# Loads of q and k as single steps of the timetable, and a timetable set anew, in a transformer layer on one core

**Profiler page.** The page is one execution under the profiler, slowest core; times in us unless marked ns, Lnnn a source line. Parts: engine busy times, 40 slices in busy tenths (PEclk is TensorE's granted clock), DMA queues, the critical chain, the costliest instruction groups (busy, mean ns, idle before and its releaser), DMA issues.

```text
span 2248.5 us, 74721 instructions
## 1 busy us (share of the span) xinstructions
PE 2035.6 (91%) x29954; PEld 1656.0 (74%) x29954; DVE 1674.7 (74%) x6555; ACT 1335.1 (59%) x2306; POOL 1174.0 (52%) x1097
## 2 busy tenths in 40 slices
PE   2889999999989999999999999999989999999985
PEld 0777777777777777777777877777777777777773
DVE  5577778777778877787777778877778787778662
ACT  3556555665656666566665656666556665656652
POOL 4555466544465544565554565645465555556330
PEclk9899999999999999999999999999999999999997
DMA  4766676565666565666565766565676566665621
GB/s 135 167 148 144 131 159 151 137 154 131 142 156 146 140 144 141 149 144 153 134 154 131 161 153 148 143 150 145 138 161 151 135 157 142 139 167 137 153 52 48
DMA packets 279810, 318.78 MB, mean 142 GB/s; under 512 B 160378, under 2 KB 252714, under 8 KB 260906
## 3 DMA queue, kind: packets, MB, share of 16 engines
q1 hardware_dynamic: 273322, 297.22, 57.7%
q0 software_dynamic: 6144, 16.79, 2.7%
HBM read 187.99 MB, written 125.85 MB: 140 GB/s over the span
## 4 chain that ended last, share of the span: by engine, by line
PE 68%; DVE 13%; issue 9%; ACT 4%; DMA 3%; POOL 2%; SPq 1%; DVEq 0%; POOLq 0%; ACTq 0%
PE ps L914 15%; PE ps L895 14%; PE ps L907 11%; PE ps L1029 8%; PE ps L956 7%; PE ps L1007 5%; PE ps L968 5%; DVE rq L815 4%; DVE mrows L740 3%; PE ps L983 3%; DVE parts L777 2%; ACT kparts L559 2%; POOL rq L537 1%; DVE ps L772 1%; DMA o_dram<-xrk 1%
## 5 line engine op out<-in xcount | busy, mean ns | idle before, releaser
L537 POOL TENSOR_TENSOR rq<-rq,mx 128x512 f32<-128x512 f32 x512 | 552.3, 1091 | 164.1 <-DVE mx L815 158.4
L815 DVE CUSTOM_DVE_ANT_0 rq<-ps,rq 128x128 f32<-128x128 f32 x2048 | 466.2, 283 | 30.8 <-PE ps L895 27.4
L627 ACT ACTIVATE rk<-ps 128x512 f32<-128x512 f32 x512 | 323.8, 650 | 252.8 <-PE ps L895 250.2
L500 POOL DMA_INDIRECT rows<-in_word,idt x128 | 154.4, 1206 | 515.3 <-DMA tyt<-in_types 286.5
L895 PE MATMUL ps<-ident,rk 128*128 128x128 f32 x2048 | 406.0, 278 | 0.0
L983 PE MATMUL ps<-kc,qs 96*128 96x128 bf16 x2048 | 380.5, 222 | 8.1 <-issue 5.1
L895 PE MATMUL ps<-ident,rq 128*128 128x128 f32 x2048 | 307.5, 275 | 17.0 <-ACT rk L627 11.4
L895 PEld LDWEIGHTS ps<-ident,rk 128*128 128x128 f32 x2048 | 294.0, 144 | 33.3 <-issue 29.4
L983 PEld LDWEIGHTS ps<-kc,qs 96*128 96x128 bf16 x2048 | 231.5, 114 | 70.5 <-issue 67.9
L895 PEld LDWEIGHTS ps<-ident,rq 128*128 128x128 f32 x2048 | 237.1, 141 | 54.9 <-POOL rq L537 34.5
L559 ACT ACTIVATE rq<-ps 128x512 f32<-128x512 f32 x384 | 206.2, 602 | 104.1 <-PE ps L956 103.9
(11 more groups left out here) (83 smaller groups left out, 3898.4 us busy)
## 6 DMA issues: line engine op xcount, KB each, us to landing
o_dram<-xrk SPq DMA_DIRECT2D x128, 256.0 KB, 4.0
k_dram<-parts SPq DMA_DIRECT2D x64, 384.0 KB, 2.5
kc_dram<-kparts SPq DMA_DIRECT2D x64, 384.0 KB, 2.7
ks<-k_dram SPq DMA_DIRECT2D x64, 384.0 KB
q_dram<-parts SPq DMA_DIRECT2D x64, 384.0 KB, 7.0
qs<-q_dram SPq DMA_DIRECT2D x64, 384.0 KB, 5.3
kc<-kc_dram SPq DMA_DIRECT2D x64, 384.0 KB, 10.0
ks<-k_dram SPq DMA_DIRECT2D x64, 256.0 KB
```

The lines of the kernel that those rows point to most:

```text
L500: gps.indirect_dma_start(rows[:, b * D:(b + 1) * D], None, word, bass.IndirectOffsetOnAxis(ap=idt[:, b:b + 1], axis=0)).then_inc(words_in, 16)
L537: gps.tensor_tensor(part, part, mx[:, GB * u:GB * (u + 1)].unsqueeze(2).broadcast_to([P, GB, S]), ALU.subtract).then_inc(centred, 1)
L627: nc.scalar.activation(pt5[:, u].rearrange("p x b y -> p b x y"), ps[bank][:, :].rearrange("p (b x y) -> p b x y", b=GB, y=2), ACT.Exp, sc ...
L815: ins = vec.tensor_tensor_reduce(out=rq3[:, n, :], in0=ps[bank][:, b * S:(b + 1) * S], in1=rq3[:, n, :], scale=1.0, scalar=LOWEST, op0=ALU ...
```

**Timings so far.**

| what | value |
|---|---|
| median of 3 runs | 2261.17 us (2252.32 to 2262.85) |
| profiled execution, time and span | 2250.37 us and 2248.5 us |
| granted TensorE clock, mean | 0.969 |
| busy TensorE matmul, VectorE, ScalarE, GpSimd | 91%, 74%, 59%, 52% |
| loads of kc, from issue to landing, median | 10.0 us |
| loads of qs, from issue to landing, median | 5.3 us |
| chain of waits, share of TensorE, VectorE, issue | 68%, 13%, 9% |

**Reference program.**

```python
h = layernorm(word[ids] + pos + typ[types]) * gamma + beta      # 128 sequences of 128 tokens, D = 256
x = layernorm(h)
q, k, v = x @ Wq, x @ Wk, x @ Wv                                # 16 heads of 16
a_q, a_k, a_v = Eq[rel], Ek[rel], Ev[rel]                       # rel: clipped distance, [128, 128]
logits = (einsum('bhld,bhmd->bhlm', q, k) + einsum('bhld,lmd->bhlm', q, a_k)
          + einsum('bhmd,lmd->bhlm', k, a_q) + einsum('lmd,lmd->lm', a_q, a_k)) * scale
attn = softmax(logits)
h = h + einsum('bhlm,bhmd->bhld', attn, v) + einsum('bhlm,lmd->bhld', attn, a_v)
x = layernorm(h); prev = x shifted by one token
xr, xk = mu_r * x + (1 - mu_r) * prev, mu_k * x + (1 - mu_k) * prev
out = h + sigmoid(xr @ W_r) * (square(relu(xk @ W_k)) @ W_v)
```

**Patch.** Each of the three groups of six loads (ks, qs, kc) becomes six steps with places of their own, instead of one step that issues six in a row. A load of qs or kc waits for the logits of the eight heads that its half of the tile holds, instead of all sixteen; kc has one semaphore for each half, and the logits wait for the first half ahead of head 0 and for the second ahead of head 8. All places in the timetable, the banks of relq and relk, and the division of their copies between ScalarE and VectorE are other ones (relq: 8 of 16 on ScalarE instead of 12; relk: 9 instead of 10).

```diff
--- before.py
+++ after.py
@@ -46,73 +46,73 @@
 LOGIT_BANK = (1, 2, 3)
 LEN = 30
 TIMETABLE = dict(
-    fetch=(-50.8, 0, 1),
-    gather=(-51.3, 4.2, 4),
-    position=(-32.4, 0, 1),
-    type=(-34.6, 0, 1),
-    stats0=(-30.5, 0, 1),
-    root0=(-32.4, 0, 1),
-    apply0=(-30.0, 0, 1),
-    gamma=(-30.8, 0, 1),
-    beta=(-30.2, 0, 1),
-    stats1=(-28.7, 0, 1),
-    root1=(-23.2, 0, 1),
-    apply1=(-25.5, 0, 1),
-    turn1=(-23.9, 0.1, 2),
-    turn1_out=(-24.0, 0.1, 2),
-    k=(-21.8, 2.0, 2),
-    k_first=(-22.3, 1.2, 2),
-    k_left=(-21.6, 1.8, 2),
-    k_second=(-21.5, 2.7, 2),
-    k_third=(-20.8, 1.7, 2),
-    k_turn=(-19.8, 1.3, 2),
-    k_load=(-15.3, 0, 1),
-    q_load=(-5.3, 0, 1),
-    kc_load=(-3.3, 0, 1),
-    q=(-19.4, 4.6, 2),
-    q_first=(-16.5, 3.4, 2),
-    q_left=(-15.9, 3.0, 2),
-    q_second=(-13.4, 3.6, 2),
-    q_third=(-14.3, 1.8, 2),
-    relq=(2.5, 0.1, 16),
-    relk=(5.0, 0.1, 16),
-    v=(4.8, 0.9, 2),
-    v_out=(5.6, 0.1, 2),
-    logits=(8.4, 1, 16),
-    centre=(9.4, 1, 16),
-    probT=(11.9, 1, 16),
-    exp_out=(13.3, 1, 16),
-    weigh=(17.9, 4, 4),
-    weigh_out=(19.4, 4, 4),
-    turn=(19.4, 4, 4),
-    turn_out=(18.9, 4, 4),
-    weigh_rel=(32.3, 0.4, 4),
-    weigh_rel_out=(32.1, 0.6, 4),
-    orel_load=(36.0, 0, 1),
-    combine=(37.8, 0, 1),
-    residual=(38.9, 0, 1),
-    stats2=(45.2, 0, 1),
-    root2=(46.2, 0, 1),
-    apply2=(47.2, 0, 1),
-    turn2=(49.8, 0.8, 2),
-    turn2_out=(51.5, 0.6, 2),
-    mix_r=(49.5, 0, 1),
-    scale_k=(53.3, 0, 1),
-    mix_k=(50.9, 0, 1),
-    gate=(53.0, 0.4, 2),
-    gate_out=(54.6, 2.1, 2),
-    key=(54.2, 3.0, 2),
-    key_out=(58.3, 1.7, 2),
-    square=(59.0, 1.5, 2),
-    value=(60.2, 1.4, 2),
-    value_out=(60.1, 3.1, 2),
-    store=(57.6, 0, 1))
+    fetch=(-56.2, 0, 1),
+    gather=(-49.6, 0.4, 4),
+    position=(-34.6, 0, 1),
+    type=(-36.8, 0, 1),
+    stats0=(-36.6, 0, 1),
+    root0=(-28.4, 0, 1),
+    apply0=(-34.3, 0, 1),
+    gamma=(-24.3, 0, 1),
+    beta=(-24.1, 0, 1),
+    stats1=(-30.4, 0, 1),
+    root1=(-23.5, 0, 1),
+    apply1=(-29.4, 0, 1),
+    turn1=(-26.5, 1.6, 2),
+    turn1_out=(-25.8, 0.2, 2),
+    k=(-22.5, 0.9, 2),
+    k_first=(-22.4, 0.8, 2),
+    k_left=(-23.0, 1.3, 2),
+    k_second=(-21.7, 0.7, 2),
+    k_third=(-22.0, 1.0, 2),
+    k_turn=(-18.7, 2.3, 2),
+    k_load=(-19.6, 1.1, 6),
+    q_load=(-6.0, 0.6, 6),
+    kc_load=(0.7, 1.4, 6),
+    q=(-18.9, 2.5, 2),
+    q_first=(-15.0, 6.0, 2),
+    q_left=(-16.4, 3.3, 2),
+    q_second=(-11.8, 4.8, 2),
+    q_third=(-16.1, 5.3, 2),
+    relq=(2.4, 0.1, 16),
+    relk=(4.9, 0.1, 16),
+    v=(2.1, 0.8, 2),
+    v_out=(2.9, 0.7, 2),
+    logits=(7.8, 1, 16),
+    centre=(12.3, 1, 16),
+    probT=(12.0, 1, 16),
+    exp_out=(16.2, 1, 16),
+    weigh=(16.2, 4, 4),
+    weigh_out=(19.3, 4, 4),
+    turn=(17.2, 4, 4),
+    turn_out=(17.0, 4, 4),
+    weigh_rel=(32.5, 0.1, 4),
+    weigh_rel_out=(32.3, 0.3, 4),
+    orel_load=(34.1, 0, 1),
+    combine=(36.7, 0, 1),
+    residual=(41.4, 0, 1),
+    stats2=(40.1, 0, 1),
+    root2=(44.9, 0, 1),
+    apply2=(44.5, 0, 1),
+    turn2=(47.7, 3.8, 2),
+    turn2_out=(51.6, 3.8, 2),
+    mix_r=(50.0, 0, 1),
+    scale_k=(55.7, 0, 1),
+    mix_k=(51.6, 0, 1),
+    gate=(53.8, 0.5, 2),
+    gate_out=(57.6, 0.7, 2),
+    key=(54.5, 0.1, 2),
+    key_out=(58.5, 0.4, 2),
+    square=(58.7, 0.8, 2),
+    value=(58.0, 0.4, 2),
+    value_out=(58.8, 3.5, 2),
+    store=(62.1, 0, 1))
 PRODUCT_BANK = dict(turn1=(6, 0), k=(7, 6), q=(0, 7), v=(6, 7),
                     turn2=(6, 7), gate=(6, 7), key=(6, 7), value=(6, 7))
-RK_BANK = (1, 5, 4, 0, 3, 2)
-RQ_BANK = (3, 1, 2, 0)
-RK_ON_SCALAR = (0, 2, 3, 5, 6, 9, 11, 13, 14, 15)
-RQ_ON_SCALAR = (0, 1, 2, 3, 4, 5, 6, 7, 10, 11, 12, 14)
+RK_BANK = (5, 4, 3, 2, 1, 0)
+RQ_BANK = (3, 0, 1, 2)
+RK_ON_SCALAR = (1, 4, 7, 9, 10, 11, 13, 14, 15)
+RQ_ON_SCALAR = (0, 1, 4, 6, 8, 10, 13, 14)
 SCALE = 1.0 / HD ** 0.5
 LOWEST = -3.4028234e38
 EPS_EMBED, EPS_NORM = 1e-12, 1e-5
@@ -253,7 +253,7 @@
         k_in = sem("k_in")
         k_turned = sem("k_turned")
         kc_out = [sem(f"kc_out{e}") for e in range(CT)]
-        kc_in = sem("kc_in")
+        kc_in = [sem(f"kc_in{e}") for e in range(CT)]
         centred = sem("centred")
         oav_out = sem("oav_out")
         orel_in = sem("orel_in")
@@ -388,16 +388,16 @@
                 sp.dma_start(dram.rearrange("k (c p) t -> c p k t", p=P)[e],
                              parts3[:, :, e * TOK:(e + 1) * TOK]).then_inc(out_done[e], 16)
 
-            def parts_to_slots(g, dram, slots, k_side, out_done, in_done):
+            def parts_to_slots(g, i, dram, slots, k_side, out_done, in_done):
 
                 row = TOK * H // CT
-                for e in range(CT):
-                    sp.wait_ge(out_done[e], 16 * (g + 1))
-                    for base, n, q0, dq, k0, dk in reversed(BLOCKS):
-                        first, step = (k0, dk) if k_side else (q0, dq)
-                        sp.dma_start(slots[base * HD:(base + n) * HD, e * row:(e + 1) * row],
-                                     bass.AP(dram.tensor, (first * D + e * P) * TOK,
-                                             [[row, HD], [step * D * TOK, n], [1, row]])).then_inc(in_done, 16)
+                e, (base, n, q0, dq, k0, dk) = i // len(BLOCKS), BLOCKS[-1 - i % len(BLOCKS)]
+                first, step = (k0, dk) if k_side else (q0, dq)
+                sp.wait_ge(out_done[e], 16 * (g + 1))
+                apart(sp)
+                sp.dma_start(slots[base * HD:(base + n) * HD, e * row:(e + 1) * row],
+                             bass.AP(dram.tensor, (first * D + e * P) * TOK,
+                                     [[row, HD], [step * D * TOK, n], [1, row]])).then_inc(in_done, 16)
 
             def through(g, name, arg):
 
@@ -408,14 +408,14 @@
             def k_third(g, e):
                 parts_to_dram(g, e, k_dram, "k", k_out, k_in)
 
-            def k_load(g):
+            def k_load(g, i):
                 if past(g):
                     through(g - 1, "relq", NRC - 1)
-                parts_to_slots(g, k_dram, ks, True, k_out, k_in)
+                parts_to_slots(g, i, k_dram, ks, True, k_out, k_in)
 
             def k_turn(g, e):
-                if e == 0 and past(g):
-                    sp.wait_ge(kc_in, 16 * SLOTS * g)
+                if past(g):
+                    sp.wait_ge(kc_in[e], 16 * SLOTS // CT * g)
                     apart(sp)
                 sp.wait_ge(k_turned, CT * g + e + 1)
                 apart(sp)
@@ -425,15 +425,15 @@
             def q_third(g, e):
                 parts_to_dram(g, e, q_dram, "q", q_out, q_in)
 
-            def q_load(g):
+            def q_load(g, i):
                 if past(g):
-                    through(g - 1, "logits", H - 1)
-                parts_to_slots(g, q_dram, qs, False, q_out, q_in)
-
-            def kc_load(g):
+                    through(g - 1, "logits", H // CT * (i // len(BLOCKS) + 1) - 1)
+                parts_to_slots(g, i, q_dram, qs, False, q_out, q_in)
+
+            def kc_load(g, i):
                 if past(g):
-                    through(g - 1, "logits", H - 1)
-                parts_to_slots(g, kc_dram, kc, True, kc_out, kc_in)
+                    through(g - 1, "logits", H // CT * (i // len(BLOCKS) + 1) - 1)
+                parts_to_slots(g, i, kc_dram, kc, True, kc_out, kc_in[i // len(BLOCKS)])
 
             def weigh_rel_out(g, c):
 
@@ -972,9 +972,10 @@
             def logits(g, u):
 
                 if u == 0:
-                    pe.wait_ge(kc_in, 16 * SLOTS * (g + 1))
                     for bank, n in left("relk", g, range(NRC)):
                         pe.wait_ge(empty[bank], n)
+                if u % (H // CT) == 0:
+                    pe.wait_ge(kc_in[u // (H // CT)], 16 * SLOTS // CT * (g + 1))
                 bank, n = place("logits", g, u)
                 pe.wait_ge(empty[bank], n)
                 for b in range(GB):
```

**After the run.** Run time went down by 3.1%.

The changed kernel takes 2183.71 us (median of 6 runs, 2177.70 to 2192.80) against 2259.57 us for the kernel before (median of 6): a ratio of 0.969, 95% interval 0.965 to 0.973. Its profiled span is 2191.0 us, 57.5 us shorter than the 2248.5 us before. The medians differ by 75.9 us: the execution profiled before (2250.37 us) was faster than all six that were timed, the one profiled after was the slowest of its six.

A forecast was written before the change was run, and what follows sets the result against it. The prediction took the kernel to be bound by TensorE where the change acts. From 2261 us it took 22 us of issue waits and 10 us of bank wait, added 10 us of new waits: 2239 us, 8 times in 10 between 2190 and 2285.

The forecast's parts named there:

- the main term: At weigh_rel and relq: spreading the q and kc loads removes a quarter of TensorE's 88 us issue waits, 22 us.
- The term for new waits: At weigh, now 1.2 units after its last probT (three before): the tighter order adds 10 us of new waits.
- The bank wait: At weigh, waiting for the bank shared with turn: three units instead of two and a half save half of 20 us, 10 us.
- The copies: ScalarE gives five copies a group to VectorE; neither engine bounds the period, so 0 us.
- The way to the other side: At the logits: third kc load, behind four o_dram stores, lands 1.5 us late per group; about 2295 us; slower 0.28.

**Why the prediction was wrong.**

The forecast was 2239 us, 1% faster, with a range down to 2190 us; the changed kernel took 2183.71 us, 3.1% less than the 2259.57 us before. The direction was right, and so was the mechanism of the main term, that a crowd of loads makes TensorE wait. The step that failed is the size of that term: a quarter of these waits, 22 us, was to go, and 84 us went. The term for new waits failed too, in size and in place: 10 us were set, 68 us came. These two errors ran opposite ways (62 and 58 us), so it is partly luck that the forecast was only 55 us off.

**The main cause.** Before the change the twelve loads of q and kc run as one burst at a DMA share of 1.03. The burst lasts into weigh_rel and relq (share 1.10 from 1002.5 to 1005 us, where weigh_rel begins at 1002.57), the steps with the most TensorE instructions per microsecond (128 in 1.4 us). TensorE stands still there with no semaphore to wait for: these are the "issue" waits, 86.9 us in all. Its instructions themselves arrive late; the last section shows this from the trace. Moving the loads off that stretch removes these waits, and putting other traffic there brings them back. The time from the end of the last issue to the first weigh_rel, in one group near the middle, puts the runs in order:

| kernel | us from last issue to weigh_rel | issue waits at weigh_rel and relq, us |
|---|---|---|
| changed kernel, with 3 MB of extra copies released by the last weigh | 0.7 (copies; two kc loads follow) | 129.2 |
| before | 7.1 | 86.9 |
| new timetable, old loads in one burst | 10.9 | 22.0 |
| old timetable, half of the loads ahead of the last logits | 11.5 | 6.4 |
| old timetable, loads at the places of the changed kernel | 13.1 | 5.7 |
| changed kernel (all q loads and two of the six kc loads) | 14.0 | 2.7 |

Two variants of the changed kernel, with the old division of copies and with a later output store, lie at 13.9 and 14.9 us with 5.0 and 3.8 us of these waits. The bursts differ in size, so the table is an order and not a law. The extra copies, with no compute step moved, made the changed kernel take 2354.27 us (one run) instead of 2183.71 us. Both halves of the change move the burst away. The new order of the compute steps alone (with its banks and copies, and the old loads) is 1.8% faster than the kernel before; the new places of the loads alone, in the old order, take the waits away too but cost time elsewhere (see the end of this section). In the old order, loads moved ahead to other places gave 2.0%. The change has 3.1%.

**The term that was mis-sized.** The quarter had no working behind it. Nearly all of these waits went: 86.9 us at the two steps fell to 2.7 us (92.5 to 4.0 us over all lines). The prediction set the kc loads behind the start of relq; in fact two of the six were issued 14 us ahead of weigh_rel, and SyncE's order held the other four behind the stores of weigh_rel's results. So the DMA engines were idle just where TensorE's instructions are densest (share 0.01 from 1030 to 1038 us, 0.02 from 1038.4 to 1045 us). That the place counts, and not only how thinly the loads are spread, shows in the run with the new order and the old burst: nearly as dense, with a share of 0.98, but earlier, it left 22.0 us.

**The bank wait.** Half of the wait of weigh for the bank that it shares with turn was to go, 10 us; 21.8 us fell to 2.5 us. It went with the new order under the old loads too (2.5 us), and stayed in the old order with the new loads (21.8 us), so it belongs to the order of the compute steps (with its banks), as argued. Another 11.4 us, waits for ScalarE's exponential, went without having been forecast.

**The copies.** The five copies a group that went from ScalarE to VectorE were put at 0 us. With the old division restored the ratio to the kernel before is 0.971 (0.966 to 0.976) against 0.969 (0.965 to 0.973), so 0 us stands. The waits behind it do shift: with the old division the logits wait 38.2 us for VectorE instead of 63.6, and relk waits 11.5 us for ScalarE instead of 6.2 us for VectorE.

**The new waits.** Ten microseconds were set against the gain, for a weigh that follows more closely on the turned probabilities that it multiplies. That place cost next to nothing (2.8 us of waits at weigh in all), but the logits now wait 63.6 us for VectorE, and relk 6.2 us. VectorE's queue holds the sum with orel (the output of weigh_rel, stored to DRAM and loaded back) ahead of its work on the logits. Orel does not come later: in one group the sum starts 19.3 us after weigh_rel began, 23.0 before. VectorE comes to it earlier, after 17.3 us instead of 22.4, now that TensorE no longer stands still and the steps are closer. So this wait is the next one behind those that were removed. In the old order too, with half of the loads earlier and nothing new ahead of orel's load, VectorE's wait for orel rose from 3.7 to 48.1 us when the issue waits went. VectorE's wait for orel and TensorE's wait for VectorE at the logits, both from 200 to 2000 us, move together in the new order: 42.1 and 35.6 us with the old division of copies, 57.1 and 42.9 us with the old loads, 73.9 and 58.4 us in the changed kernel, 88.1 and 69.9 us with the output's store issued later. No run took the wait for orel away, so that all of the 63.6 us come from it is borne out by this order, not shown by its removal; the first pair differs from the third in the copies alone, so VectorE's share of them counts as well.

**The way to the other side.** The third kc load, behind the o_dram stores, was to reach the logits 1.5 us late, which gave 2295 us. (From the prediction's own figures, 1017.6 and 10.0 us against 1026.56 us, it is 1.0 us.) The 10.0 us had been taken in the burst. Out of it, loads of that size land after a median of 4.6 us, and in the changed kernel no logits waited for kc. Yet a slowdown by SyncE's order is real: the same load places in the old timetable made the kernel 4.4% slower (1.044, 1.040 to 1.048), though not by kc. The loads there delayed orel and the ids, TensorE waited 73.4 us for VectorE and 69.9 us for GpSimd, and its own work took 61.6 us longer than before, at a mean granted clock of 0.904 instead of 0.969. So in these runs the places paid only with a timetable that made room for what stands behind them in SyncE's queue.

**What to carry to other kernels.**

Read an "issue" wait in the stretch with the most instructions per microsecond together with the DMA share just ahead of it: here moving loads alone was worth 2.0%, about as much as a new order of all other steps (1.8%). When a load is moved in an in-order queue, list what now stands behind it there, and which engine's queue has that at its head; the price appears on that engine. Waits that are removed from a bound engine are partly taken up by the next-latest thing, so count the gain after the next wait, here 88.5 us of issue waits gone and 62.2 us given back at the logits.

**What the runs showed of the hardware that was not expected.**

TensorE can be held up by DMA traffic that carries none of its data: with 3 MB of extra copies per group it stood still for up to 5.1 us in the middle of weigh_rel, with no semaphore to wait for. The profile page of the kernel before lists an instruction queue among the DMA queues (packets, MB, share of 16 engines):

```profile
q8 instruction: 239, 3.92, 0.8%
```

These are packets of 16.4 KB each. The Trainium skill ("Runtime: NRT & Kernel Launch", section "Instruction fetch mechanics") says that an engine's instructions are fetched by DMA in blocks of 16 KiB with 256 instructions, and that the cost of crossing a block is mostly hidden. The packet size agrees, as does their number: the trace has 61,293 instructions of TensorE (59,908 matmuls and weight loads, the rest nearly all waits for semaphores), and 61,293 / 256 = 239. That the cost is hidden holds in the changed kernel (2.7 us) and not under traffic (86.9 us before, 129.2 us with the extra copies); there the measurement decides.

The trace also keeps the start and the length of every packet, and they tie the stops to these fetches. In the kernel before, 52 stops of more than 0.4 us make up 85.6 of the 86.9 us. Each ends 1.2 to 2.0 us after the end of a packet of this queue, and all 52 fall, to within two instructions, on the same place of TensorE's stream counted in blocks of 256. With the extra copies it is 40 stops, 128.7 of the 129.2 us, at the same place and 1.2 to 1.8 us after a packet. The packets take no longer than elsewhere (a median of 1.1 us in the kernel before, in the changed one and with the copies), so it is their start that is late: with the copies 32 of the 40 began only after TensorE had stopped, one of them at 1042.03 us in the stop that began at 1040.1 us, with the DMA engines at a share of 0.98 from 1040 to 1045 us. What holds a packet's start back among the other transfers, the trace does not show.

Here a wait in the middle of dense work cost more than its length. After the stop of 4.29 us under extra traffic, from 1040.1 to 1044.4 us, the granted clock was 0.50 from 1045 to 1050 us (1.2 GHz), and the eight matmuls with w_v took 3.76 us there, against 1.97 us at the full clock in the changed kernel. Over the span TensorE was busy for 2095.6 us instead of 2032.2 us, so 63.4 us of that kernel's loss lie in slower work and not in the waits.
